# First row maxima from float32 products in four row tiles, and attention heads in eight blocks

### What is the reference?

```python
# L0: three GRU steps
m = jnp.einsum('bnd,de->bne', h, weight[i]); aggr = jnp.einsum('bst,bsd->btd', A, m)
h = _gru_cell(aggr, h, w_ih, w_hh, b_ih, b_hh)
...
# L1: masked multi-head attention, HEADS = 8, HEAD_DIM = 16
scores = jnp.einsum('bhqd,bhkd->bhqk', q, k) / jnp.sqrt(jnp.float32(d))
scores = jnp.where(mask, scores, jnp.float32(-1000000000.0))
w = jax.nn.softmax(scores, axis=-1)
ctx = jnp.einsum('bhqk,bhkd->bhqd', w, v)
return ctx @ Wo + bo
...
# L2 (elu, mask) and L3 (relu): one-head attention
e = jax.nn.leaky_relu(f1[:, :, None] + f2[:, None, :], negative_slope=ALPHA)
attention = jax.nn.softmax(jnp.where(adj > 0, e, NEG_BIG), axis=2)
h_prime = jnp.einsum('bij,bjo->bio', attention, Wh)
...
h = jnp.maximum(_layernorm(x, axis=-1), 0.0)
x = x + _L1_gnn_ref(h, adj, L1_gnn_Wq, L1_gnn_Wk, L1_gnn_Wv, L1_gnn_Wo, L1_gnn_bo)
```

### What was edited?

- The last GRU state is turned and added to x in one PSUM bank (x comes in by a product with the identity); the statistics of the normalisation read that bank, and ScalarE copies the sum to xs.
- Two more projections give the queries and keys of the first two heads in four row tiles of 32. The maxima of the first block come from float32 products of these.
- Parts are made by ScalarE copying a bank to bfloat16, and TensorE subtracting the part in that bank by a product with minus the identity.
- The heads are worked through in eight blocks (half of the queries, pair of heads) of 8 maxima and 16 exponentials, where there were four pairs of 16 maxima and 32 exponentials. The rows are moved block by block, part of them by GpSimd's queue.
- A block's context is picked and turned by small products, divided with nodes on partitions, and projected for each half of the nodes. The first half's projection, residual and normalisation come during the last blocks.
- The counts of filling products change (WARM_QKV 14 to 5, WARM_NORM 20 to 12, WARM_FIRST_MAXIMA 10 to 5; WARM_ROWS, WARM_BACK and WARM_LEAD go).

```diff
+BLOCKS = 2 * PAIRS
+UNITS = 2 * TH
+BLOCK_STEPS = 4
+HEAD_STEPS = BLOCKS * BLOCK_STEPS
+LEAD_ROWS = 2
+TILES = 16
...
+        PROJECTIONS = ((0, 0, 4), (1, 0, 5), (1, 1, 6), (0, 1, 4))
+        LESS = ((0, 0), (1, 0), (2, 0), (0, 1), (1, 1), (2, 1), (3, 0), (3, 1))
+        V_BANKS = (7, 5)
+        FIRST_BANKS = (2, 1, 3)
...
+        row_stream = [("row", b, i) for b in range(BLOCKS) for i in range(UNITS)]
+        lead_uses = row_stream[:UNITS] + [("max", 0)] + row_stream[UNITS:UNITS + LEAD_ROWS]
+        def uses_by_step():
+            left = row_stream[UNITS + LEAD_ROWS:]
+            steps, ended = [], None
+            for g in range(HEAD_STEPS):
+                rows = [left.pop(0) for _ in range(min(len(left), 3 if g < 4 else 2))]
+                uses = list(rows)
+                if ended is not None:
+                    uses.insert(1, ("max", ended))
+                ended = next((b for _, b, i in rows if i == UNITS - 1), None)
+                b, s = g // BLOCK_STEPS, g % BLOCK_STEPS
+                if b and s == 2:
+                    uses.append(("pick", b - 1))
+                if b == PAIRS:
+                    uses += {3: [("turn_ctx", 0)]}.get(s, [])
+                elif b == PAIRS + 1:
+                    uses += {0: [("project", 0)], 1: [("scale", 0)], 3: [("turn_x", 0)]}.get(s, [])
+                elif b == BLOCKS - 1 and s == 0:
+                    uses.append(("alone",))
+                steps.append(uses)
+            return steps
...
+            for hp in range(2):
+                query_rows(sp, 0, hp)
+            for b in range(BLOCKS):
+                hp, c = b % PAIRS, halves[b // PAIRS]
+                sp.wait_ge(S["maxrow_ready"], b + 1)
+                for a in range(2):
+                    sp.dma_start(q_rows[ROWS:ROWS + PARTS, 2 * hp + a, c],
+                                 maxrow[a * PARTS * TH:(a + 1) * PARTS * TH, b % 2, :]).then_inc(max_in[b], 16)
+                if b + 2 < BLOCKS:
+                    query_rows(sp, (b + 2) // PAIRS, (b + 2) % PAIRS)
...
+                key_rows_of(pool, hp)
+            pool.wait_ge(max_in[0], 16 * 2)
+            for hp in range(2, PAIRS):
+                key_rows_of(pool, hp)
...
+            after_gru = [normalise_steps(h, bank=back_bank[h]) for h in range(2)]
...
-            for h in range(2):
-                dve.wait_ge(S["back_ready"], h + 1)
-                link(v.tensor_tensor(flat(xs, h), psum[:, h, :], flat(xs, h), ALU.add))
-            normalise(0, 1)
-            def rest_of(n):
-                part, c, scale = (qp, kp)[n // 2], halves[n % 2], (HD ** -0.5, 1.0)[n // 2]
-                dve.wait_ge(S["part1_ready"], n + 1)
-                v.scalar_tensor_tensor(out=workn[:, n // 2, c], in0=psum[:, n, :], scalar=scale, in1=part[:, 0, c],
-                                       op0=ALU.mult, op1=ALU.subtract).then_inc(S["rest_ready"], 1)
-            def third_of(n):
-                part, c = (qp, kp)[n // 2], halves[n % 2]
-                dve.wait_ge(S["part2_ready"], n + 1)
-                v.tensor_tensor(part[:, 2, c], workn[:, n // 2, c], part[:, 1, c], ALU.subtract).then_inc(S["part3_ready"], 1)
-            for n in range(4):
-                rest_of(n)
-            for n in range(4):
-                third_of(n)
+            for _ in range(2):
+                next(after_gru[0])
...
+            for _ in range(2):
+                next(after_gru[0])
+            for _ in range(NORM_FIRST):
+                next(after_gru[1])
+            for steps in after_gru:
+                next(steps, None)
             dve.wait_ge(late_in, 16 * len(late_loads))
             v.tensor_copy(select_s[:], row_tile_s[:, :, None].to_broadcast([PARTS * TH, TH, P])).then_inc(consts_ready, 1)
+            v.tensor_scalar(minusb_s[:], ident_s[:], -1.0, None, ALU.mult).then_inc(consts_ready, 1)
+            for h in range(2):
+                dve.wait_ge(S["first_psum"], 1 + 2 * h)
+                v.tensor_copy(first_k[:, halves[h]], psum[:, FIRST_BANKS[h], :]).then_inc(S["firstk_ready"], 1)
+            def flat_bank(bank):
+                return psum[:, bank, :].rearrange("p (t d) -> p t d", t=TH)
...
+                elif kind == "pick":
+                    b = use[1]
+                    o = psum[:, bank, 0:UNITS * PICK].rearrange("p (t a c) -> p t a c", t=TH, a=2)
+                    over = rcp[:, b % 2, :].rearrange("p (t a) -> p t a", a=2)
+                    ts, hp = slice(b // PAIRS * TH, (b // PAIRS + 1) * TH), b % PAIRS
+                    if b >= 2:
+                        dve.wait_ge(S["slot_free"], slot_at[("pick", b - 2)] + 1)
+                    link(v.reciprocal(over, o[:, :, :, HD]))
+                    v.tensor_tensor(ctx_nat[:, ts, 2 * HD * hp:2 * HD * (hp + 1)].rearrange("p t (a d) -> p t a d", a=2),
+                                    o[:, :, :, 0:HD], over[:, :, :, None].to_broadcast([P, TH, 2, HD]), ALU.mult
+                                    ).then_inc(S["slot_free"], 1)
...
+                elif kind == "project":
+                    h = use[1]
+                    x_h = xs[:, h * TH:(h + 1) * TH, :]
+                    v.tensor_tensor(x_h, flat_bank(bank), x_h, ALU.add).then_inc(S["slot_free"], 1)
                     dve.wait_ge(S["slot_free"], n + 1)
-                    dve.sem_inc(S["divided"], 1)
-            def last_contexts():
-                n = slot_at[("sum", PAIRS - 1)]
-                hp = PAIRS - 1
...
+            for h in range(2):
+                act.wait_ge(S["var_ready"], 2 + h + 1)
+                a.copy(xs[:, h * TH:(h + 1) * TH, :].rearrange("p t d -> p (t d)"), psum[:, back_bank[h], :]).then_inc(S["xs_saved"], 1)
...
-            def first_of(n):
-                act.wait_ge(S["proj_ready"], n + 1)
-                a.activation((qp, kp)[n // 2][:, 0, halves[n % 2]], psum[:, n, :], ACT.Copy,
-                             scale=(HD ** -0.5, 1.0)[n // 2]).then_inc(S["part1_ready"], 1)
-            def second_of(n):
-                act.wait_ge(S["rest_ready"], n + 1)
-                a.copy((qp, kp)[n // 2][:, 1, halves[n % 2]], workn[:, n // 2, halves[n % 2]]).then_inc(S["part2_ready"], 1)
-            for n in range(4):
-                first_of(n)
-            for n in range(4):
-                second_of(n)
+            act.wait_ge(S["first_psum"], 2)
+            a.copy(first_q, psum[:, FIRST_BANKS[2], :]).then_inc(S["firstq_ready"], 1)
+            def part_of(n, p):
+                keys, h, bank = PROJECTIONS[n]
+                if p == 0:
+                    act.wait_ge(S["proj_ready"], n + 1)
+                else:
+                    act.wait_ge(S["less_ready"], LESS.index((n, p - 1)) + 1)
...
+            def save_context(b):
+                act.wait_ge(S["pv_done"], BLOCK_STEPS * (b + 1))
+                if b >= 2:
+                    act.wait_ge(S["slot_free"], slot_at[("pick", b - 2)] + 1)
+                a.copy(pvs[:, b % 2, :], psum[:, 7, :]).then_inc(S["pair_saved"], 1)
+            for n in range(TILES * BLOCKS):
+                act.wait_ge(S["score_ready"], n + 1)
+                if n >= PROBS:
+                    act.wait_ge(S["pv_done"], (n - PROBS) // 4 + 1)
+                a.activation(work[:, n % PROBS, :], psum[:, 4 + n % 3, :], ACT.Exp, scale=HD ** -0.5).then_inc(S["prob_ready"], 1)
+                if n >= TILES and n % TILES == 3:
+                    save_context(n // TILES - 1)
+            save_context(BLOCKS - 1)
...
+            def add_x(h):
+                pe.wait_ge(S["t_ready"], 2 * (LAYERS - 1) + h + 1)
+                mm(psum[:, back_bank[h], :], ident_s[:], xs[:, h * TH:(h + 1) * TH, :].rearrange("p t d -> p (t d)"),
+                   start=True, stop=False, skip_group_check=True)
+            def add_state(h):
+                pe.wait_ge(S["h_ready"], 2 * (LAYERS - 1) + h + 1)
+                for t in range(TH):
+                    mm(psum[:, back_bank[h], t * P:(t + 1) * P], hT[:, (h * TH + t) * P:(h * TH + t + 1) * P], ident_s[:],
+                       start=False, stop=True, skip_group_check=True).then_inc(S["back_ready"], 1)
+            add_x(0)
+            add_state(0)
+            add_x(1)
...
+            def first_product(bank, i, h):
+                at = slice(SLOT * (i % 2 + 2 * h), SLOT * (i % 2 + 2 * h + 1))
+                return mm(psum[:, bank + h, :], first_q[at, i // 2 * P:(i // 2 + 1) * P], first_k[at, halves[h]], start=True, stop=True)
...
+                        last = (first_product(bank, i, h) if b == 0 else
+                                mm(psum[:, bank + h, :], q_rows[0:ROWS, head, t * P:(t + 1) * P],
+                                   k_rows[0:ROWS, head, halves[h]], start=True, stop=True))
...
+                elif kind == "pick":
                     pe.wait_ge(S["pair_saved"], use[1] + 1)
-                    last = mm(psum[:, bank, :], slotsum_s[:], pvs[:, use[1] % 2, :], start=True, stop=True)
+                    for t in range(TH):
```

(143 more changed lines are left out.)

380 lines of the change are left out of this document (153 added, 227 removed).

### What does the profiler show before the change?

The page is one execution under the profiler, slowest core; times in us unless marked ns, Lnnn a source line. Parts: engine busy times, 40 slices in busy tenths (PEclk is TensorE's granted clock), DMA queues, the critical chain, the costliest instruction groups (busy, mean ns, idle before and its releaser), DMA issues.

```text
span 327.5 us, 4244 instructions; the slowest of 8 cores (323.0 to 327.5 us)
## 1 busy us (share of the span) xinstructions
PE 303.3 (93%) x1532; PEld 139.5 (43%) x1532; DVE 214.6 (66%) x450; ACT 139.3 (43%) x260; POOL 58.1 (18%) x44
## 2 busy tenths in 40 slices
PE   8978999999988799999999899999989899997994
PEld 3423444444532233323332333222465278753784
DVE  4885537167649958826893988325066797859882
ACT  1406235162720025575555655567502536325550
POOL 2004999982200000000000000000006000110000
PEclk9999999999997979999999999999999999999999
DMA  6999400000189700000000000000000000000000
GB/s 163 319 310 349 159 0 0 2 1 0 41 135 121 90 2 0 2 2 2 0 0 4 18 0 0 4 16 18 1 0 2 1 0 2 0 2 0 0 33 34
DMA packets 6260, 15.01 MB, mean 46 GB/s; under 512 B 1488, under 2 KB 1616, under 8 KB 6240
## 3 DMA queue, kind: packets, MB, share of 16 engines
q1 hardware_dynamic: 6144, 14.55, 18.3%
q0 software_dynamic: 96, 0.20, 0.2%
HBM read 10.63 MB, written 0.52 MB: 34 GB/s over the span
## 4 chain that ended last, share of the span: by engine, by line
PE 67%; DVE 13%; issue 6%; DMA 6%; ACT 5%; SPq 2%; POOL 1%; DVEq 0%; ACTq 0%
PE banks L1028 9%; PE banks L1197 9%; PE banks L1015 8%; PE banks L1017 8%; PE banks L957 7%; DMA k_rows<-in_adj 5%; PE banks L893 3%; PE banks L847 2%; PE banks L1103 2%; PE banks L903 2%; PE banks L1165 2%; DVE junk L591 2%; PE banks L1161 2%; PE banks L905 2%; PE banks L904 2%
## 5 line engine op out<-in xcount | busy, mean ns | idle before, releaser
L762 ACT ACTIVATE work<-banks 128x512 f32<-128x512 f32 x128 | 68.0, 602 | 75.1 <-PE banks L1017 75.1
L515 DVE CUSTOM_DVE_ANT_0 junk<-banks,noedge 128x1024 bf16<-128x1024 f32 x64 | 76.9, 1224 | 18.4 <-PE banks L957 16.0
L1015 PE MATMUL banks<-noedge_t,identb_s 128*128 128x512 bf16 x128 | 48.7, 381 | 0.4 <-ACT work L762 0.4
L1017 PE MATMUL banks<-q_rows,k_rows 99*128 99x512 bf16 x128 | 48.6, 379 | 0.0
L298 POOL TENSOR_TENSOR rstd<-var,minus_half 128x4 f32<-128x4 f32 x8 | 8.1, 1020 | 200.5 <-DVE var L409 200.5
L957 PE MATMUL banks<-k_rows,q_rows 96*128 96x512 bf16 x128 | 39.3, 395 | 3.6 <-DVE rowmax L515 1.6
L847 PE MATMUL banks<-edge 128*128 128x512 f16 x133 | 33.4, 396 | 1.1 <-DVE rowmax L515 0.5
L1197 PEld LDWEIGHTS banks<-wh,work 128*128 128x128 f32 x256 | 31.7, 191 | 5.9 <-ACT work L828 2.1
L1028 PE MATMUL banks<-work,vp 128*32 128x512 f32 x256 | 33.8, 605 | 0.0
L1197 PE MATMUL banks<-wh,work 128*128 128x129 f32 x256 | 33.2, 278 | 0.5
L828 ACT ACTIVATE work<-work 128x512 f32<-128x512 f32 x32 | 20.0, 630 | 19.7 <-DVE work L619 16.5
(11 more groups left out here) (155 smaller groups left out, 354.9 us busy)
## 6 DMA issues: line engine op xcount, KB each, us to landing
stage<-in_adj SPq DMA_DIRECT2D x4, 512.0 KB, 11.1
k_rows<-in_adj SPq DMA_DIRECT2D x4, 512.0 KB, 14.4
stage<-in_adj_t SPq DMA_DIRECT2D x4, 512.0 KB, 13.2
k_rows<-in_adj_t SPq DMA_DIRECT2D x4, 512.0 KB, 14.3
q_rows<-qp SPq DMA_DIRECT2D x6, 192.0 KB, 6.6
k_rows<-kp SPq DMA_DIRECT2D x6, 192.0 KB, 13.5
late_s<-in_late_pack SPq DMA_DIRECT2D x1, 647.0 KB, 16.0
gru_s<-in_gru_pack SPq DMA_DIRECT2D x1, 579.0 KB, 6.9
```

Of the source, the lines that this page charges most:

```text
L515: v.tensor_tensor_reduce(junk[:, n % 2, :], two_banks(bank), noedge[:, t, :], 1.0, LOWEST, ALU.add, ALU.max, rowmax[:, hp, a * T + t:a * T ...
L762: a.activation(work[:, n % PROBS, :], psum[:, 4 + n % 3, :], ACT.Exp).then_inc(S["prob_ready"], 1)
L1015: mm(psum[:, 4 + n % 3, :], identb_s[:], noedge_t[:, kt, (j % 2) * HALF:(j % 2 + 1) * HALF], start=True, stop=False)
L1017: mm(psum[:, 4 + n % 3, :], k_rows[0:ROWS + PARTS, 2 * hp + j // 2, kt * P:(kt + 1) * P], q_rows[0:ROWS + PARTS, 2 * hp + j // 2, (j % 2) ...
```

### How long did it take before?

| what | value |
|---|---|
| timed executions | 328.56 and 329.07 us |
| profiled execution, its own time | 329.73 us |
| its span on the slowest core | 327.5 us (cores 323.0 to 327.5) |
| granted TensorE clock, median of each die | 0.995 and 0.985 |
| TensorE busy | 303.3 us, 93% of the span |
| VectorE busy | 214.6 us, 66% |
| ScalarE busy | 139.3 us, 43% |
| GpSimd busy | 58.1 us, 18% |
| first and last exponential of L1 start at | 120.0 and 235.5 us |
| chain that ended last, by engine | PE 67%, DVE 13%, issue 6%, DMA 6%, ACT 5% |

### Faster or slower?

Run time went down by 3.0%.

The changed kernel takes 319.44 us (median of the timed executions) against 328.99 us for the kernel before, timed beside it. The ratio is 0.970, 95% interval 0.9677 to 0.9724: 9.5 us faster, and half a microsecond outside the range that ended at 319. Executions in which one die ran at a lower clock throughout are left out of every ratio here, and of the times given for the experiments.

The account below looks back on a forecast made before the run. The prediction took the first maxima and row moves to bound the kernel ahead of the first exponential, and TensorE to be full over the scores. 328.8 - 18 + 5 - 3.5 gave about 312 us, range 305 to 319.

Parts of the forecast that it names:

- hT is ready about 2.5 us earlier, by adding the residual in a bank: Before the first maxima: normalisation loses its residual addition, an estimated 2.5 us, so hT is ready near 81.5 instead of 84.03.
- From hT to the first maximum 2.5 us: Between hT and VectorE's first maximum: projection, copy and product together take 2.5 us.
- Eight maxima at VectorE's 1.15 us, 9.2 us in all: Ahead of the first exponential: eight first maxima from float32 products instead of sixteen, taking 9.2 us.
- 6.3 us from the last maximum to the first exponential: End of the wait before the exponentials: the old 6.3 us stay, giving a first exponential at 99.5.
- The rows of two pairs must land, hence 102: Ahead of the first exponential: 1.15 MB of row moves take 10.5 us from near 86, putting the first exponential at 102.
- the 99.5 that the maxima gave: First exponential's time from hT near 81.5, plus 2.5, 9.2 and 6.3 us, before allowing for the row moves.
- The scores' stretch grows by 5 us: Over the scores, where TensorE has no gap: row units, saves and small products, less old sums and projection, charged 5 us.
- four more saves with a pause of 0.9 us each: Over the scores: four more saves of the context bank, each a pause of about 0.9 us, within the 5 us charged.
- The way from the last context to the second attention layer loses 3.5 us: Behind the last context, 14.6 us to the next first maximum: with half the nodes already normalised, about 3.5 us less.
- The strongest way to the other side, rows landing late at each of eight blocks, 330 us: At eight block starts: late small moves stop TensorE 2.5 us each, its clock falls; about 330 us, chance of slower 0.03.
- the two signs against each other: Over the whole kernel: 18 us and 3.5 us gained outside the scores, against 5 us added within them.
- the lead: The stretch up to the first exponential, forecast to end at 102 instead of 120.00, 18 us earlier.

### Why the kernel is faster, and by less than predicted

**The main cause.** The first exponential of the attention layer starts 12.3 us earlier (120.00 to 107.73 us from the start, on the slowest cores), because it waits for 8 row maxima of VectorE and not for 16 (two of the next block are taken ahead of it as well), and because they are taken sooner. When six more of the next block's were put ahead of it, the kernel took 325.1 us instead of 319.4; part of that was a fall of the granted clock to 0.50 on all cores, in the longer wait. When the first maxima were taken from the moved rows as before, without the float32 products and with filling products in the wait, it took about 322.2 us. So the smaller number of maxima is the larger part of the gain, the float32 products 2.8 us of it.

**What gave a part back.** The stretch from the first exponential to the last saved context grew by 6.5 us, from 117.3 to 123.8. TensorE is full there before (first line) and after (second line); its busy time, the figure behind the comma, grew by 6.3 us, its idle time by 0.2:
```profile
120.00:237.31 117.31, 115.96 (x627) 38.15 (x625) 72.64 (x115) 69.16 (x131) 0.00 (x0) 1.00 0.02 5
107.73:231.56 123.83, 122.24 (x689) 45.85 (x699) 80.94 (x177) 72.80 (x135) 8.11 (x14) 1.00 0.08 17
```
So each addition counts at TensorE's price. What went from the stretch, the sums, the old projection and the turning of three pairs' maxima:
```profile
L967 PE MATMUL banks<-pvs,late_s 128*128 128x512 f32 x6 | 3.4, 644 | 0.0
L978 PE MATMUL banks<-late_s,xn 96*128 96x128 f32 x16 | 2.1, 281 | 0.0
L963 PE MATMUL banks<-identb_s,maxpart 128*48 128x128 bf16 x3 | 0.7, 237 | 0.0
```
and what came, the picks, the turning of seven blocks' maxima, and the projection of the first half with the turns of its context and of its normalised state:
```profile
L1064 PE MATMUL banks<-late_s,pvs 128*128 128x34 f32 x56 | 7.4, 276 | 0.0
L1059 PE MATMUL banks<-identb_s,maxpart 128*24 128x128 bf16 x7 | 1.6, 224 | 0.3 <-DVE maxpart L616 0.3
L1075 PE MATMUL banks<-late_s,ctxT 128*128 128x128 f32 x8 | 1.2, 288 | 0.0
L1070 PE MATMUL banks<-gru_s,ctx_nat 128*128 128x128 f32 x4 | 0.7, 288 | 0.0
L1080 PE MATMUL banks<-gru_s,xn 128*128 128x128 f32 x4 | 0.7, 287 | 0.0
```
Six more row units come to that, 2.8 us. The busy times (the figure behind the bar) come to 11.6 + 2.8 - 6.2 = 8.2 us, more than the 6.5 measured, since neighbouring groups overlap at their ends; the bill gives the order of the terms and not their exact sizes. One term was measured by a run: with three quarters of the picks of seven blocks left out the stretch was 119.15 us, 4.7 less, and the kernel took 314.3 us.

Point by point against the prediction, which said 312 us in a range of 305 to 319:

- *hT is ready about 2.5 us earlier, by adding the residual in a bank.* It was ready at 82.24 instead of 84.03 on the slowest cores. The median core of each trace gives 1.6 us. Right in kind, 0.7 to 0.9 us too large.
- *From hT to the first maximum 2.5 us.* Wrong: 5.65 us on the slowest core, 4.1 on the other seven. TensorE ran three float32 projections of a full bank (0.86 us each) and one more ahead of the first product. The other 1.55 us on the slowest core was a fall of the granted clock to 0.50. With four more filling products no core of the trace showed it and the kernel took 318.2 us, but that difference lies within the noise and the fall comes and goes, on 14 of 48 cores in six traces without them.
- *Eight maxima at VectorE's 1.15 us, 9.2 us in all.* This is the step that failed most. They took 12.8 us. The prediction kept the pace that the rows of before showed, where a unit's two products cost TensorE about 0.43 us and VectorE was the full engine (18.67 us of 19.00), and charged the new products nothing. A unit's float32 products take 1.06 us of TensorE, and two projections, half of the values and six part products stand between them; VectorE waited. With the products made in bfloat16 (0.32 us a unit) the same eight maxima took 10.1 us and the kernel 316.5 us.
- *6.3 us from the last maximum to the first exponential.* 7.1 us: the transposition of the maxima started 3.1 us behind the cut into parts (0.9 before), for in TensorE's order the second query half's projection and parts, the second half of the values and five filling products stood ahead of it. Moving the parts and the values behind it cut that to 0.83 us, but then the key rows of the next block, landing at 104.5 us, held the scores, and on six of eight cores some 1.3 us of the 2.3 were won ahead of the first exponential.
- *The rows of two pairs must land, hence 102.* This reserve of 2.5 us over the 99.5 that the maxima gave was put on the wrong thing. Moved in small pieces per block (32 KB for queries, 64 KB for keys), the rows were in time in the changed kernel: the DMA share while the first maxima ran was 0.32, against 0.98 before. They are the next limit, not the first. In sum the first exponential came at 107.7, 5.7 us later than predicted, and that is most of the miss of 7.4 us.
- *The scores' stretch grows by 5 us.* 6.5 us. The size was near, the reason not: four more saves with a pause of 0.9 us each made up most of the 5, while the picks were called small. The saves cost no time that the traces show, as TensorE's idle time in the stretch grew by 0.2 us in all, though no run left them out; the picks are the largest addition.
- *The way from the last context to the second attention layer loses 3.5 us.* 2.8 us, 14.6 to 11.8.
- *The strongest way to the other side, rows landing late at each of eight blocks, 330 us.* It did not happen: TensorE was idle for 1.6 us in the whole stretch.

So the direction and the two signs against each other were right, and the lead was mis-sized: 12.3 us where 18 were forecast. The prediction looked only at the engine that was full in the stretch before, and gave the engine that was to receive the work no bill for the eight units. In the old stretch of the maxima TensorE was already busy for 15.23 of 19.00 us, filling products included.

What stays open: how much earlier hT alone would have made the kernel, since the residual in a bank was not undone by itself; the 1.6 to 1.8 us come from the two traces only. The smaller number of maxima was not undone with the old block of 16 either, only with six of the next block put ahead. A kernel with four row tiles used at once for two units together was not tried. And whether four more filling products keep the clock up is not settled.

### What carries over to other kernels?

When a change takes a wait away by giving work to another engine, write down that engine's queue for the new stretch, instruction by instruction, before any price of the old stretch is used; the old pace holds only as long as the old engine is still the full one. Work that can be moved from a stretch bound by one engine into one bound by another is priced on both sides: a row unit here cost 1.15 us or more ahead of the scores and 0.47 us among them. Small products are not small where TensorE is full: a block's four picks, eight matmul instructions of 34 columns, took about 1.0 us.

### What did the runs show of the hardware?

Two row tiles cost what four cost. The trace records a float32 product as two matmul instructions. Eight instructions on all four tiles (four float32 products of 512 columns) had TensorE for 1.07 us until the next full-array weight load (86.71 to 87.78), and four instructions on two tiles also 1.06 us (89.18 to 90.24). In the changed kernel only the first two units go together; the others pay for two tiles each. Two float32 instructions one after the other on the full array take 0.86 us, so a group on tiles takes 0.2 us more than the two that each tile has to make; with bfloat16 it is 0.32 against 0.22 us. The Trainium skill's page "TensorEngine Tiling (Array Packing)", section "Key Properties", says that a change of the tiling mode drains TensorE; the extra 0.1 to 0.2 us agree with that, but no run isolates them.

A float32 product of 512 columns takes TensorE 0.86 us and a bfloat16 one 0.22 us in these traces. The Trainium skill's page "FP8 and Floating Point Precision", section "TensorE Precision Notes", gives four passes for true float32, which agrees with that ratio.

The granted clock fell to 0.50 for over 3 us on one core of eight of the changed kernel, although TensorE had been idle there for no more than 0.8 us at a time; before the fall came small products and a wait for the normalisation. Kernels with the same code up to that point showed the fall on one to four of their cores, 14 of 48 in six traces, so one trace with it or without it proves little; with four more filling products in that gap none of eight cores showed it. With sixteen maxima ahead of the first exponential, where TensorE waited for VectorE at each unit, the clock fell to 0.50 on all eight cores for nearly 7 us.
